# Masks of the exponential steps as integer products on GpSimd, in slots 2 to 7 of a four-layer attention and expert kernel

## The edit

For phases 2 to 7 and attention steps 0 to 5, the two mask matmuls are left out and the scores start the bank. ScalarE's exponentials are then unmasked, and GpSimd multiplies them as integers in place by a tile cap of 0 or 1 (two products of 128 x 512 per step). It does so for two steps at a time, at the odd steps 3, 5 and 7, after VectorE's split of that step's maxima; times_v waits for the products and is placed one step later, and so are the copy and the turn of the sums that follow it. Steps 6 and 7 keep the mask matmuls. So that rows and columns without any valid key come out as before, TensorE counts the keys of each column with a matmul against ones (count_keys), VectorE marks the empty columns, makes the cap, and opens empty rows and columns in the masks; the copy of q_stack goes from ScalarE to VectorE and sets empty columns to zero. GpSimd's conversions of later masks move to other steps.

```diff
@@ -56,6 +56,7 @@
 STRIP = 32
 HH = HEADS // 2
 PAIR = 2 * S
+CAPPED = STEPS - 2
@@ -117,6 +118,10 @@
         ident = sb("ident", [P, P])
         ident_r = sb("ident_r", [P, P], F32R)
         ident_b = sb("ident_b", [P, P], BF16)
+        ones_b = sb("ones_b", [P, P], BF16)
+        cap = sb("cap", [P, TT, S], I32)
+        empty_cols = sb("empty_cols", [P, S])
+        empty_rows = sb("empty_rows", [P, TT])
@@ -290,7 +298,23 @@
 
             return (x_loaded[n % LANES], 16) if n < LANES and kind == 0 else (x_new[n % LANES], 2 * (n // LANES) + kind)
 
-        mask_steps = {(0, 0): 1, (1, 2): 2, (1, 7): 3, (2, 2): 4, (2, 7): 5, (3, 2): 6, (4, 2): 7}
+        mask_steps = {(0, 0): 1, (1, 2): 2, (1, 7): 3, (2, 0): 4, (2, 8): 5, (3, 8): 6, (4, 8): 7}
+
+        def capping(n):
+
+            return LAG <= n < 2 * LANES
+
+        def caps_before(n):
+
+            return sum(CAPPED for m in range(n) if capping(m))
+
+        def late(n):
+
+            return capping(n)
+
+        def count_bank(n):
+
+            return ybank[:, 0:S] if filling(n - 1) else ybank[:, S:2 * S]
 
         def masks_for(n):
 
@@ -422,6 +446,17 @@
                         pool.tensor_scalar(mask[b][o][:, :, :], mask_in[i % 2], 0.0, -BIG,
                                            ALU.is_equal, ALU.mult).then_inc(mask_made, 1)
 
+                def cap_probs(n, s):
+
+                    k = STEPS * n + s
+                    pool.wait_ge(exp_done, k + 1)
+                    if s == 0:
+                        pool.wait_ge(cap_made, n - LAG + 1)
+                    for j in range(2):
+                        p = probs[:, k % PROBS, j, :, :].bitcast(I32)
+                        last = pool.tensor_tensor(p, p, cap[:, :, :], ALU.mult)
+                    last.then_inc(capped, 1)
+
                 def rstd(ln, n):
                     pool.wait_ge(ln.aggr_done, TT * (n + 1))
                     pool.tensor_scalar(ln.var_eps[:, :], ln.mean_var[:, :, 1], EPS, None, ALU.add)\
@@ -534,14 +569,19 @@
                                 pool.tensor_scalar(bo[l][:, :], bo[l][:, :], tanh_g[:, l:l + 1], None, ALU.mult)\
                                     .then_inc(bo_scaled, 1)
                             pool.wait_ge(bo_scaled, 3)
-                        if a is not None and s == 6:
-                            residual_with_bias(a)
                         if s == 5 and nxt is not None:
                             rstd(an, nxt)
                         if s == 6 and prev is not None:
                             rstd(fn, prev)
+                        if a is not None and s == 6:
+                            residual_with_bias(a)
+                        if a is not None and capping(a) and s % 2 and 3 <= s < STEPS:
+                            pool.wait_ge(max_lo, GROUPS * a + s // 2 + 1)
+                            cap_probs(a, s - 3)
+                            cap_probs(a, s - 2)
                         if slot == 0 and s == 6:
                             make_decay()
+                            pool.memset(ones_b[:, :], 1.0).then_inc(ident_made, 1)
 
 
             @block.tensor
@@ -640,27 +680,35 @@
                 def exp_scores(n, s):
                     layer, b = n // LANES, n % LANES
                     pe.wait_ge(ident_made, 4)
+                    open_bank = capping(n) and s < CAPPED
                     if layer < 2:
-                        pe.wait_ge(mask_made, masks_for(n))
+                        if capping(n):
+                            pe.wait_ge(mask_opened, n - LAG + 1)
+                        else:
+                            pe.wait_ge(mask_made, masks_for(n))
                     else:
                         pe.wait_ge(decay_made, 1)
                     if n or s:
                         pe.wait_ge(exp_done, STEPS * n + s)
-                    for j in range(2):
-                        score_bias(mm, sexp[:, j, :], b, layer)
+                    if not open_bank:
+                        for j in range(2):
+                            score_bias(mm, sexp[:, j, :], b, layer)
                     pe.wait_ge(qm_ready, GROUPS * n + s // 2 + 1)
                     for t in range(TT):
                         for j in range(2):
                             h = 2 * s + j
                             last = mm(sexp[:, j, t * S:(t + 1) * S], k_stack[strip(h), n % 2, h // GH, t * P:(t + 1) * P],
-                                      qm_stack[strip(h), h // GH % 2, :], start=False, stop=(t == TT - 1),
+                                      qm_stack[strip(h), h // GH % 2, :], start=open_bank and t == 0, stop=(t == TT - 1),
                                       skip_group_check=True)
                     last.then_inc(exp_psum, 1)
 
                 def times_v(n, g):
 
                     layer = n // LANES
-                    pe.wait_ge(exp_done, STEPS * n + 2 * g + 2)
+                    if capping(n) and 2 * g < CAPPED:
+                        pe.wait_ge(capped, caps_before(n) + 2 * g + 2)
+                    else:
+                        pe.wait_ge(exp_done, STEPS * n + 2 * g + 2)
                     if g == 0:
                         pe.wait_ge(v_ready, n + 1)
                         pe.wait_ge(v_zeroed, 2)
@@ -745,6 +793,8 @@
                         pe.wait_ge(y_acc, done)
                     elif n:
                         pe.wait_ge(x_new[(n - 1) % LANES], 2 * ((n - 1) // LANES) + 2)
+                    if e == EXPERTS - 1 and capping(n + LAG + 1):
+                        count_keys(n + LAG + 1)
                     for t in range(TT):
                         o = ybank[:, t * D:(t + 1) * D]
                         if layer == 2:
@@ -771,6 +821,16 @@
                                   start=True, stop=True)
                     last.then_inc(bias_psum, 1)
 
+                def count_keys(n):
+
+                    pe.wait_ge(ident_made, 5)
+                    pe.wait_ge(mask_made, masks_for(n))
+                    if filling(n - 1):
+                        pe.wait_ge(qm_ready, GROUPS * n - 1)
+                    for t in range(TT):
+                        last = mm(count_bank(n), ones_b[:, :], mask[n % LANES][1][:, t, :], start=(t == 0), stop=(t == TT - 1))
+                    last.then_inc(keys_counted, 1)
+
                 def sum_step(slot, s):
 
                     a, _, _, prev = phases(slot)
@@ -778,9 +838,9 @@
                         times_v(prev, GROUPS - 1)
                     if prev is not None and s == 1:
                         turn_sums(prev, 1)
-                    if a is not None and s in (4, 6):
-                        times_v(a, s // 2 - 2)
-                    if a is not None and s == 7:
+                    if a is not None and s - late(a) in (4, 6):
+                        times_v(a, (s - late(a)) // 2 - 2)
+                    if a is not None and s == 7 + late(a):
                         turn_sums(a, 0)
 
                 kv_project(0)
@@ -802,6 +862,8 @@
                                 max_scores(a, 0)
                             if s % 2 and s + 1 < STEPS:
                                 max_scores(a, s + 1)
+                            if s == STEPS and capping(nxt):
+                                count_keys(nxt)
                             if s % 2 == 0 and 2 <= s <= STEPS:
                                 turn_max(a, s // 2 - 1)
                             if s % 2 == 0 and s < STEPS:
@@ -974,7 +1036,7 @@
                         if slot == 0 and s == 4:
                             act.wait_ge(w_small, SMALL)
                             act.activation(tanh_g[:, :], gates[:, :], ACT.Tanh).then_inc(tanh_made, 1)
-                        if a is not None and s == 3 + HH // 2:
+                        if a is not None and s == 3 + HH // 2 + late(a):
                             copy_sums(a, 0)
 
                         glu = f is not None and f // LANES == 2 and s <= STEPS
@@ -997,7 +1059,7 @@
                         gated_next = prev is not None and prev // LANES == 2
                         if gated_next and s == STEPS + 1:
                             exp_logits(prev)
-                        if nxt is not None and s == STEPS + 1:
+                        if nxt is not None and s == STEPS + 1 and not capping(nxt):
                             copy_q_stack(nxt)
                         if prev is not None and s == STEPS + 1 and not gated_next:
                             exp_logits(prev)
@@ -1083,7 +1145,10 @@
 
                     layer, b = n // LANES, n % LANES
                     if s == 0:
-                        dve.wait_ge(*(mask_made, masks_for(n)) if layer < 2 else (decay_made, 1))
+                        if capping(n):
+                            dve.wait_ge(empty_opened, n - LAG + 1)
+                        else:
+                            dve.wait_ge(*(mask_made, masks_for(n)) if layer < 2 else (decay_made, 1))
                     dve.wait_ge(max_psum, STEPS * n + s + 1)
                     if s == 0 and n:
```

(50 more changed lines are left out.)

## The computation

```python
x = x + tanh(g_xattn[0]) * xattn0(layernorm(x), ctx, ctx, mask_ik1, ...)
x = x + tanh(g_ffn[0]) * ffn0(layernorm(x), ...)
x = x + tanh(g_xattn[1]) * xattn1(layernorm(x), ctx, ctx, mask_ik0, ...)
...
# xattn0 and xattn1
scores = einsum('bhqd,bhkd->bhqk', qh, kh) / sqrt(8)
scores = where(mask == 0, -1e9, scores)
attn = softmax(scores, axis=-1)
ctx = einsum('bhqk,bhkd->bhqd', attn, vh)
```

## The kernel as it stood

| | before |
|---|---|
| median of three runs | 798.26 us |
| the profiled execution's time | 796.2 us |
| its span | 794.5 us |
| granted TensorE clock, mean | 0.981 of full speed |
| PE busy | 738.6 us, 93% |
| DVE busy | 521.3 us, 66% |
| ACT busy | 398.3 us, 50% |
| POOL busy | 104.1 us, 13% |
| chain that ended last | PE 81%, DVE 10%, issue 4%, ACT 3% |

### Profiler output for the unedited kernel

How to read it: one execution, slowest core, us unless ns; L and a number is a source line. 1 busy time by engine, 2 the same in 40 slices (tenths; PEclk the granted TensorE clock), 3 DMA queues, 4 the chain that set the end, 5 groups by cost and what they waited for, 6 DMA issues and landing times.

```text
span 794.5 us, 17744 instructions
## 1 busy us (share of the span) xinstructions
PE 738.6 (93%) x6288; PEld 606.0 (76%) x6320; DVE 521.3 (66%) x2338; ACT 398.3 (50%) x739; POOL 104.1 (13%) x166
## 2 busy tenths in 40 slices
PE   4888999999999999999999998898999999999997
PEld 3454877878878788787888886666666788897987
DVE  6687666666577665755556559898989865654232
ACT  1444445454445667677676753433342454555443
POOL 6496132020000000000010100000000001000000
PEclk9778999999999999999999999999999999999999
DMA  5626401000001140000000001100000000000000
GB/s 158 194 67 167 109 28 54 2 2 1 2 2 41 54 120 2 2 1 1 1 2 1 2 2 41 40 1 2 1 2 1 1 2 1 8 2 9 1 8 7
DMA packets 22294, 22.70 MB, mean 29 GB/s; under 512 B 3248, under 2 KB 16064, under 8 KB 22208
## 3 DMA queue, kind: packets, MB, share of 16 engines
q1 hardware_dynamic: 22208, 21.57, 9.8%
HBM read 21.04 MB, written 0.52 MB: 27 GB/s over the span
## 4 chain that ended last, share of the span: by engine, by line
PE 81%; DVE 10%; issue 4%; ACT 3%; SPq 0%; DMA 0%; ACTq 0%; DVEq 0%
PE ybank L550 25%; PE hbank L550 22%; PE smax L550 13%; PE sexp L550 11%; PE cbank L550 7%; DVE smax L1095 2%; PE cbank L685 2%; DVE qm_stack L1115 1%; DVE acc L1250 1%; ACT probs L905 1%; DVE q_lo L1036 1%; DVE up_lo L1121 1%; DVE row_max L1095 1%; DVE gelu_t L1230 1%; PE smax L569 0%
## 5 line engine op out<-in xcount | busy, mean ns | idle before, releaser
L905 ACT ACTIVATE probs<-sexp 128x1024 f32<-128x1024 f32 x96 | 98.4, 1025 | 118.4 <-PE sexp L550 118.0
L943 ACT ACTIVATE hidden<-hbank,hid_bias 128x256 f32<-128x256 f32 x256 | 100.5, 475 | 75.4 <-PE hbank L550 75.2
L550 PE MATMUL ybank<-down_a,hidden 128*128 128x128 f32 x1024 | 129.4, 279 | 1.6 <-DVE acc L1250 1.6
L550 PEld LDWEIGHTS ybank<-down_a,hidden 128*128 128x128 f32 x1024 | 119.3, 192 | 8.1 <-issue 2.3
L1095 DVE CUSTOM_DVE_ANT_0 smax<-smax,mask 128x256 f32<-128x256 f32 x224 | 88.2, 455 | 53.1 <-PE smax L550 47.9
L550 PE MATMUL hbank<-normed_hi,up_hi 128*128 128x256 f32 x384 | 116.3, 303 | 1.4 <-ACT hidden L943 1.3
L550 PE MATMUL hbank<-normed_lo,up_hi 128*128 128x256 f32 x384 | 107.8, 281 | 0.0
L550 PE MATMUL hbank<-normed_hi,up_lo 128*128 128x256 f32 x384 | 107.7, 281 | 0.0
L1250 DVE SCALAR_TENSOR_TENSOR acc<-ybank,gate_use,acc 128x128 f32<-128x128 f32 x224 | 67.9, 345 | 50.6 <-PE ybank L550 50.2
L550 PEld LDWEIGHTS hbank<-normed_hi,up_hi 128*128 128x128 f32 x384 | 72.4, 189 | 9.3 <-issue 6.6
L550 PE MATMUL smax<-k_stack,q_stack 32*128 32x256 f32 x480 | 61.3, 329 | 18.6 <-DVE qm_stack L1115 14.0
(11 more groups left out here) (204 smaller groups left out, 1289.8 us busy)
## 6 DMA issues: line engine op xcount, KB each, us to landing
up_in<-in_up_w SPq DMA_DIRECT2D x24, 256.0 KB, 2.6
pre_act<-in_mask SPq DMA_DIRECT2D x16, 256.0 KB, 2.9
glu_w<-in_glu_w SPq DMA_DIRECT2D x3, 512.0 KB, 5.6
x<-in_x SPq DMA_DIRECT2D x4, 128.0 KB, 4.1
ctx_t<-in_ctx_t SPq DMA_DIRECT2D x4, 128.0 KB, 4.0
out<-x SPq DMA_DIRECT2D x4, 128.0 KB, 1.8
wk<-in_wk SPq DMA_DIRECT2D x4, 64.0 KB, 2.8
wv<-in_wv SPq DMA_DIRECT2D x4, 64.0 KB, 2.6
```

Source lines behind the costliest of these rows:

```text
L550: return nc.tensor.matmul(o, lhs, rhs, **kw)
L905: last = act.activation(probs[:, k % PROBS, :, :, :].rearrange("p j t n -> p (j t n)"), sexp[:, :, :].rearrange("p j n -> p (j n)"), ACT.Exp)
L943: last = act.activation(hidden[:, done % 2, 2 * u + c, :], hbank[:, u, c * S:(c + 1) * S], func, bias=hid_bias[layer][:, e, 2 * u + c:2 * ...
```

## Measured

The edit hardly moved the run time (-0.4%).

The changed kernel takes 794.91 us, the median of seven runs (794.26 to 799.10), against 799.55 us for seven runs of the kernel before. The ratio is 0.996 with a 95% interval of 0.9946 to 0.9974: the kernel became faster by 0.4%, about 3.2 us, half of the 6.4 us forecast.

The account below looks back on a forecast made before the run. The prediction took TensorE to bound slots 2 to 7. About 10 us from left-out mask matmuls, less 1.8 for counts and 1.8 for VectorE's added work, made 6.4 us gained: 792 us, range 785 to 801.

Parts of the forecast that it names:

- The step that failed: Slots 2 to 7: times_v comes one step later to give GpSimd's products room; no cost was charged for it.
- Even steps: Slots 2 to 7: each even step without its two mask matmuls gives back 0.44 us of TensorE, 18 x 0.44 = 7.9 us.
- Odd steps: Slots 2 to 7: TensorE still waits for VectorE's qm_stack sum; gain 0.05 us each, 0.3 us for a slot's last.
- Counts and VectorE's work: Slots 2 to 7: column-count matmuls cost about 0.3 us per slot, VectorE's added work 0.3; 1.8 us in all for each.
- The products are off the path: GpSimd's four products make 5.1 us, or 7.9 at the mask conversion's cost, within two steps of 9.4 us.
- The forecast's contrary case: Products and VectorE contend in SBUF; 0.6 us lost in each of 18 odd steps; 803 us with late times_v; slower 0.22.

## Review

### Why the gain came out at half the forecast

The forecast was 6.4 us (792 us from 798.26); the measured ratio of 0.996 is 3.2 us, and slots 2 to 7 of the traces, the six that the change acts in, are 3.07 us shorter. The direction was right. The step that failed is the one that moved times_v (the matmuls of the exponentials with v) one step later, with the copy and the turn of the sums behind it, and put that at nothing. This move is the main cause of the outcome: by the slots it cost 5.2 us.

- **The order was taken as free, and cost 5.2 us.** The forecast used the later place of times_v only as room for GpSimd. But the copy of the sums on ScalarE and their turn on TensorE moved with it, into step 8, where ScalarE makes the k and q parts of the next phase. In the program the copy stands behind the q part, which waits for the query projection; so in slots 2 to 5 TensorE's matmuls idle 0.96 to 1.05 us at the turn (1.36 us before its weight loads in slot 3). With the copy alone put ahead of these parts, the kernel took 792.51 us (ratio 0.9922), and slots 2 to 5 each lost 1.2 to 1.3 us. With the later order alone added to the kernel before, it took 804.64 us (1.0054), and slots 2 to 4 each grew by 1.1 to 1.2 us, slot 5 by 0.63, all six by 4.2. Both ways round the same wait comes and goes.
- **Slots 6 and 7 kept their gain** of 1.60 and 1.42 us. With experts of layer 1 in the slot, TensorE's order puts the exponentials' scores of step 6 between the projection and the turn, so that the copy (317.35 to 317.94 us in slot 6) is done when the turn starts at 318.00.
- **Even steps give the 0.44 us of their two mask matmuls: right.** With these matmuls left out of the even steps alone, and the copy ahead, the six slots were 7.18 us shorter than before; with 0.88 us of added work (below) that is 8.06, where 18 x 0.44 made 7.9.
- **Odd steps give almost nothing: right, and still charged too high.** In an odd step TensorE waits for VectorE's qm_stack in any case. With the mask matmuls put back in the odd steps of the kernel with the copy ahead, its six slots grew by 1.13 us in all, where 18 pairs at 0.44 us would be 7.9. The forecast put about 2 us for them into its sum, and its own terms (0.3 us for the last odd step of a slot, 0.05 for each other) make 2.4. In slot 3 the last one gave 0.22 us and the others nothing.
- **Counts and VectorE's work: charged 3.6 us, cost 0.9 by the slots.** Without the counts of keys, the marks, the opened masks and VectorE's copy of q_stack the six slots were 0.88 us shorter, with the wait on the sums still in place. VectorE is busy 32 us longer in the whole run, and nearly all of it fits its idle time: its idle time ahead of the maxima fell from 47.4 to 13.1 us.
- **The products are off the path: right, but for one place.** One takes 1.30 us, and TensorE shows no wait for one. (Two steps were taken to last 9.4 us, for which no row was shown; in slot 3 of the trace before, the sums into qm_stack start 9.2 to 10.1 us apart.) Without any product, five of six slots kept their length within 0.03 us; slot 5 became 0.66 us shorter.

With the terms as the runs have them, the sum comes out: 7.9 us of the even steps and 1.1 of the odd ones, less 0.9 of added work, are 8.1 us, and the kernel with the copy ahead is 8.3 us shorter than before in its six slots. Less 5.2 that leaves 3.1 us (this last step holds by itself, as the 5.2 us are the difference of these two kernels; the order alone on the kernel before gives 4.2). The terms left in the forecast came to 6.4 where the runs have 8.3, and the one left out took away 5.2: what the forecast charged too high hid part of what it had missed.

The forecast's contrary case was that products and VectorE slow each other until the maxima come late in each odd step. The maxima didn't: VectorE's 192 of them take 455 ns beside the products and 456 without. But the mechanism acts in one of the 18 odd steps. In slot 5 VectorE splits weights ahead of its sum into qm_stack; beside the products that took 1.47 us in place of 0.68, and TensorE waited 0.76 us for the sum in place of 0.18.

### What to carry to other kernels

When a consumer is moved later to give a new engine room, follow everything that moves with it, and on each engine look at what it now stands behind in program order: an instruction whose input is long ready may sit behind one that waits for another engine. Work taken from a bound engine is worth its time only where that engine goes on to work that is ready; in a gap that ends with another engine's result, it is worth nothing. The lengths of slots, between marks of one instruction, settle differences that medians of whole runs can't: in the seven traces here the slots from 8 on, which no edit touched, agree within 0.2 us, all but slot 10.

### What the runs showed of the hardware

GpSimd's products stretch some instructions of VectorE and not others. The normalisation (one tensor in SBUF, output in SBUF) went from a mean of 386 ns without products to 770 with them, and the split of weights (two inputs in SBUF) from 682 to 1050, while the maxima, which read PSUM and a mask, stayed at 456 and 455. These are means over groups of which only a part runs beside a product. The Trainium skill, GPSIMD Engine Reference, section Key points, says that GpSimd shares its SBUF interfaces with VectorE and contends with instructions in a two-port mode or with two SBUF inputs. These traces agree for the split and for the maxima; in which mode the normalisation ran, no trace here shows.

On GpSimd an int32 product of 512 columns takes 1299 ns (mean of 72) and the one float sum of 512 columns in the kernel before took 1272 ns, 2% less. The Trainium skill, GPSIMD Engine Reference, section Instruction dispatch, puts the floor for two inputs at about 2.5 cycles per element; at the 1.2 GHz of the same page's section Specifications that makes an estimate of 1.07 us for 512 elements. The trace agrees with a floor: the measured 1.27 to 1.30 us lie above it.

Outside the slots that the change touches, slot 10 lasted 42.39 us before, 43.33 after and 41.32 to 42.29 in the other runs, and slot 2 began at 78.7 to 83.7 us. The cause of either is open; it limits what one span can tell.
